# Later layers of a two-layer decoder: steps cut in halves and re-ordered on four engines, and the recurrent input on VectorE

**Trace summary.** How to read it: one execution, slowest core, us unless ns; L and a number is a source line. 1 busy time by engine, 2 the same in 40 slices (tenths; PEclk the granted TensorE clock), 3 DMA queues, 4 the chain that set the end, 5 groups by cost and what they waited for, 6 DMA issues and landing times.

```text
span 427.7 us, 6448 instructions
## 1 busy us (share of the span) xinstructions
PE 386.2 (90%) x2394; PEld 239.7 (56%) x2394; DVE 287.9 (67%) x770; ACT 219.2 (51%) x289; POOL 160.4 (38%) x276
## 2 busy tenths in 40 slices
PE   7969999999999999999968999999769676999992
PEld 6645666666666566565444645664324346667462
DVE  7756668667776877678475444355189985898585
ACT  8636566555655565557324132356797560324530
POOL 5202223332333233365240104402804891487841
PEclk9969999999999999999969999999999886999998
DMA  2553654266668412100000000000000000000002
GB/s 89 154 130 82 213 167 129 104 211 154 156 153 202 157 55 57 57 0 2 2 0 1 2 2 0 0 2 0 1 2 0 1 0 0 2 1 2 0 26 74
DMA packets 16790, 25.51 MB, mean 60 GB/s; under 512 B 2379, under 2 KB 6603, under 8 KB 16760
## 3 DMA queue, kind: packets, MB, share of 16 engines
q1 hardware_dynamic: 16760, 25.10, 21.2%
HBM read 17.76 MB, written 7.34 MB: 59 GB/s over the span
## 4 chain that ended last, share of the span: by engine, by line
PE 69%; DVE 15%; ACT 5%; POOL 4%; issue 3%; DMA 2%; SPq 1%; POOLq 0%; DVEq 0%; ACTq 0%
PE ps L1381 12%; PE ps L1204 10%; PE ps L1389 10%; PE ps L1247 10%; PE ps L1224 9%; PE ps L1400 3%; DVE hid L1033 3%; PE ps L1215 2%; DVE xc L1018 2%; PE ps L1256 2%; PE ps L1232 2%; POOL rstd L407 1%; PE ps L1267 1%; DVE xc L1030 1%; PE ps L1468 1%
## 5 line engine op out<-in xcount | busy, mean ns | idle before, releaser
L586 ACT ACTIVATE probs<-ps 128x1024 f32<-128x1024 f32 x80 | 81.8, 1024 | 65.9 <-PE ps L1224 65.9
L1204 PE MATMUL ps<-km,qm 128*128 128x512 f32 (+3 forms) x256 | 70.6, 375 | 4.8 <-DMA km<-qk_stacks 4.7
L387 POOL TENSOR_SCALAR_AFFINE_SELECT probs<-probs 128x256 f32<-128x256 f32 (+1 forms) x80 | 36.2, 453 | 83.6 <-ACT probs L586 83.5
L1204 PEld LDWEIGHTS ps<-km,qm 128*128 128x128 f32 x256 | 43.2, 197 | 33.9 <-issue 19.9
L1224 PE MATMUL ps<-qm,km 128*128 128x512 f32 (+3 forms) x256 | 59.5, 344 | 1.2 <-DVE negmax L736 0.6
L730 DVE TENSOR_REDUCE negmax<-ps 128x2 f32<-128x1024 f32 x32 | 38.9, 1218 | 20.7 <-PE ps L1209 20.6
L1381 PE MATMUL ps<-tiles,rw 128*128 128x512 f32 x96 | 44.8, 606 | 5.4 <-ACT tiles L631 3.8
L1247 PE MATMUL ps<-probs,vx 128*32 128x256 f32 (+3 forms) x512 | 47.7, 445 | 0.6 <-POOL vx L375 0.4
L1389 PE MATMUL ps<-rw,hid 128*128 128x128 f32 x256 | 34.4, 295 | 6.4 <-DVE hid L1037 4.8
L1224 PEld LDWEIGHTS ps<-qm,km 128*128 128x128 f32 x256 | 38.0, 194 | 3.8 <-DVE negmax L736 1.1
L631 ACT ACTIVATE tiles<-ps 128x512 f32<-128x512 f32 x21 | 12.4, 595 | 52.0 <-PE ps L1256 52.0
(11 more groups left out here) (185 smaller groups left out, 680.6 us busy)
## 6 DMA issues: line engine op xcount, KB each, us to landing
qm<-qk_stacks SPq DMA_DIRECT2D x15, 384.0 KB
qk_stacks<-qk_hi SPq DMA_DIRECT2D x16, 256.0 KB, 4.9
tw_sb<-in_tw SPq DMA_DIRECT2D x8, 512.0 KB, 6.5
km<-qk_stacks SPq DMA_DIRECT2D x60, 48.0 KB
rw<-in_restw SPq DMA_DIRECT2D x4, 664.5 KB, 4.5
qk_stacks<-qk_lo SPq DMA_DIRECT2D x8, 256.0 KB, 5.2
xs<-in_x SPq DMA_DIRECT2D x4, 256.0 KB, 3.7
out<-tiles SPq DMA_DIRECT2D x4, 256.0 KB, 2.3
```

Of the source, the lines that this page charges most:

```text
L387: pool.affine_select(out=v[:, :, 0:P], in_=v[:, :, 0:P], pattern=[[0, n], [1, P]], compare_op=ALU.is_ge, fill=0.0, base=0, channel_multipl ...
L586: act.activation(probs[:, G % 2, u * UNIT:(u + 1) * UNIT].rearrange("p (a n) -> p a n", a=2), bank(2 * slots["keys", G, u], 2), ACT.Exp, s ...
L1204: pe.matmul(s[:, c:c + w], qm[:, n, 0, i * P:(i + 1) * P], km[:, n * HG + j, 0:w], start=(c % 512 == 0), stop=False)
```

**Timings so far.**

| | before |
|---|---|
| median of 3 runs, us | 428.79 (427.16 to 432.68) |
| profiled execution: time / span, us | 429.55 / 427.7 |
| TensorE (PE) busy | 386.2 us, 90% of the span |
| VectorE (DVE) busy | 287.9 us, 67% |
| ScalarE (ACT) busy | 219.2 us, 51% |
| GpSimd (POOL) busy | 160.4 us, 38% |
| mean granted TensorE clock | 0.963 |

**Computes.**

```python
x = x + attention(ln(x))                                  # layer 0
x = x + gelu_expert(ln(x), ctx)                           # XA: gated product with the context
# FFN: weights mixed for each batch from 8 sets, by a gate
g   = (relu(h @ gate_w1.T + gate_b1) @ gate_w2.T + gate_b2).mean(axis=1)
mW1 = W1 + einsum('be,efh->bfh', g, TW1); mW2 = W2 + einsum('be,ehf->bhf', g, TW2)
x   = x + gelu(h @ mW1.T + mb1) @ mW2.T + mb2             # h = ln(x)
# layer 1, recurrent block: r = ln(x), xn = rmsnorm(r)
gate, xc = split(xn @ W_in.T)                             # 256 + 256 columns
xc = causal_conv1d(xc, conv_w, K=4) + conv_b
forget, inp = split(xc @ W_gates.T + b_gates)
alpha = exp(-8 * softplus(forget_base) * sigmoid(forget))
beta  = sqrt(1 - alpha**2 + 1e-6)
h = scan(h[t] = alpha[t] * h[t-1] + beta[t] * sigmoid(inp[t]) * xc[t])
r = r + (gelu(gate) * h) @ W_out.T
x = x + r + (gelu(mgate) * mx) @ W_shrink.T               # mgate, mx = split(rmsnorm(r) @ W_grow.T)
x = x + ln(x) @ W1.T + part2 + b                          # XA2
x = x + layernorm(t + relu(t @ w1 + b1) @ w2 + b2)        # EXPERT, t = ln(x): a last norm LAST
```

**Modification.** Steps of the later layers get a second half with the key `H_OF + step` and a place of its own: the two pairs of the four products of HIDDEN, REC_IN, GATES, GROW and EXPERT_HIDDEN, the token tiles 0, 1 and 2, 3 of FFN_OUT and LAST_VAR, the two mixed weights, the two channels of the convolution, the exponential and the square of DECAY, the recurrent input and the scan, and on GpSimd the root for the norm and the work on the side. All four tables get new places. In `recurrent_input`, VectorE forms (tanh + 1) * xc as one scalar_tensor_tensor over 128x1024; GpSimd's step DECAY (a tensor_scalar and a tensor_tensor over the same tile) is gone. For the recurrent block's norm GpSimd makes the root that the normalisation needs as a step of its own, ahead of the one for the residual. Each engine still runs a fixed list.

```diff
 
                 if k == XA:
                     pool.wait_ge(S["att_var"], b + 1)
+                elif k == REC:
+                    pool.wait_ge(SB["ln_rstd"][b], REC + 1)
                 else:
                     pool.wait_ge(SB["ln_var"][b], k)
                 if k == RMS:
                     pool.tensor_tensor(rstd[:, b, 0:NT], sumsq[:, b, :], halfpow[:, 0:NT], ALU.pow)\
                         .then_inc(SB["ln_rstd"][b], 1)
                     return
-                if k == REC:
-                    pool.tensor_tensor(rstd[:, b, NT:2 * NT], meanvar[:, b, :, 1], halfpow[:, 0:NT], ALU.pow)\
-                        .then_inc(SB["ln_rstd"][b], 1)
                 pool.tensor_scalar(vareps[:, b, 0:NT], meanvar[:, b, :, 1], 1.0, EPS, ALU.mult, ALU.add)\
                     .then_inc(SB["eps_done"][b], 1)
...
+                elif n == REC_VAR and not later:
+                    pool.wait_ge(SB["ln_var"][b], REC)
+                    pool.tensor_tensor(rstd[:, b, NT:2 * NT], meanvar[:, b, :, 1], halfpow[:, 0:NT], ALU.pow)\
+                        .then_inc(SB["ln_rstd"][b], 1)
                 elif n == REC_VAR:
                     norm_rstd(REC, b)
                 elif n == REC_IN:
                         last = pool.tensor_scalar(y[:, b, i, :], xs[:, b, i, :], meanvar[:, b, i, 0:1],
                                                   rstd[:, b, i:i + 1], ALU.subtract, ALU.mult)
                     last.then_inc(S["y_ready"], 1)
-                elif n == DECAY:
-
-                    pool.wait_ge(S["gates_sig"], 4 * b + 4)
-                    pool.wait_ge(S["conv_done"], b + 1)
-                    pool.tensor_scalar(rec[:, b], rec[:, b], 1.0, 1.0, ALU.add, ALU.mult).then_inc(S["sx_half"], 1)
-                    pool.wait_ge(S["sx_half"], b + 1)
-                    pool.tensor_tensor(rec[:, b], rec[:, b], xc[:, b], ALU.mult).then_inc(S["sx_done"], 1)
+                elif n == INNER_SUM and not later:
+                    norm_rstd(RMS, b)
                 elif n == INNER_SUM:
-                    norm_rstd(RMS, b)
-
                     pool.wait_ge(S["hx_done"], b + 1)
                     pool.tensor_tensor(side[:, b], xs[:, b], y[:, b], ALU.add).then_inc(S["hx_side"], 1)
+                elif n == XA2_VAR and not later:
...
+                elif n == REC_IN:
                     for c in range(HC):
 
                         act.wait_ge(S["z_psum"], 4 * b + 3 + c)
                         act.activation(xc[:, b, c, :], bank(2 + c), ACT.Identity, bias=wr("convb")[:, c:c + 1],
                                        scale=wr("convw")[:, c * KCONV + 3:c * KCONV + 4]).then_inc(S["conv0"], 1)
...
                 elif n == GATES:
-                    if b == 0:
+                    if b == 0 and not later:
                         act.wait_ge(S["dve_const"], REC_CONST)
-                    for m in range(4):
+                    for m in pair:
                         act.wait_ge(S["gates_psum"], 4 * b + m + 1)
 
                         act.activation(hid[:, b, m, :], bank(m % 2), ACT.Tanh, scale=0.5,
                                        bias=hbg[:, m:m + 1]).then_inc(S["gates_sig"], 1)
-                elif n == DECAY:
+                elif n == DECAY and not later:
...
+                elif n == DECAY:
                     act.wait_ge(S["alpha_done"], b + 1)
                     act.activation(beta[:, b], alpha[:, b], ACT.Square).then_inc(S["alpha_sq"], 1)
...
+            def convolve(b, c):
+                steps_done()
+                dve.wait_ge(S["conv0"], HC * b + c + 1)
+                for k in range(1, KCONV):
+
+                    last = dve.scalar_tensor_tensor(
+                        xc[:, b, c, k:T], ps[:, 2 + c, 0:T - k],
+                        wr("convw")[:, c * KCONV + 3 - k:c * KCONV + 4 - k], xc[:, b, c, k:T],
+                        ALU.mult, ALU.add)
+                    if k < KCONV - 1 or c < HC - 1:
+                        step(last)
+                    if k < KCONV - 1:
+                        steps_done()
+                if c == HC - 1:
+                    last.then_inc(S["conv_done"], 1)
+
+            def recurrent_input(b):
+                dve.wait_ge(S["gates_sig"], 4 * b + 4)
+                dve.wait_ge(S["conv_done"], b + 1)
+                step(dve.scalar_tensor_tensor(rec[:, b], rec[:, b], 1.0, xc[:, b], ALU.add, ALU.mult))
+                dve.wait_ge(S["beta_done"], b + 1)
+                steps_done()
+                step(dve.tensor_tensor(xc[:, b], rec[:, b], beta[:, b], ALU.mult))
 
             def recurrence(b):
-                dve.wait_ge(S["sx_done"], b + 1)
-                dve.wait_ge(S["beta_done"], b + 1)
-                step(dve.tensor_tensor(xc[:, b], rec[:, b], beta[:, b], ALU.mult))
                 steps_done()
                 for c in range(HC):
                     last = dve.tensor_tensor_scan(rec[:, b, c, :], alpha[:, b, c, :], xc[:, b, c, :],
...
                 elif n == MIX:
-                    mixed_bias(b)
-                    mixed_weights(b)
+                    if later:
+                        mixed_weights(b)
+                    else:
+                        mixed_bias(b)
...
                 elif n == GATES:
-                    convolve(b)
+                    convolve(b, int(later))
                 elif n == SCAN:
-                    recurrence(b)
+                    if later:
+                        recurrence(b)
+                    else:
+                        recurrent_input(b)
...
             def tensor_step(n, b):
-                if n >= T_OF:
+                later = n >= H_OF
+                pair = (2, 3) if later else (0, 1)
+                if later:
+                    n -= H_OF
+                elif n >= T_OF:
                     norm_T(NORM_STEPS.index(n - T_OF), b)
                     return
-                if n in NORM_STEPS:
+                elif n in NORM_STEPS:
                     pe.wait_ge(SB["lnT_ready"][b], NORM_STEPS.index(n) + 1)
...
+                elif n == MIX and not later:
                     pe.wait_ge(S["gmix_ready"], b + 1)
                     if b == 0:
                         pe.wait_ge(S["tw_loaded"], 128)
                     mixed(2, b, tw1_sb).then_inc(S["mix1_psum"], 1)
                     read[2] = (S["mix1_done"], b + 1)
+                elif n == MIX:
                     mixed(3, b, tw2_sb).then_inc(S["mix2_psum"], 1)
                     read[3] = (S["mix2_done"], b + 1)
                 elif n == FFN_OUT:
-                    pe.wait_ge(S["mix2_done"], b + 1)
-                    pe.wait_ge(S["u_ready"], FC * (b + 1))
+                    if not later:
+                        pe.wait_ge(S["mix2_done"], b + 1)
+                        pe.wait_ge(S["u_ready"], FC * (b + 1))
...
                 elif n == GATES:
-                    pe.wait_ge(S["conv_done"], b + 1)
-                    for m in range(4):
+                    if not later:
+                        pe.wait_ge(S["conv_done"], b + 1)
+                    for m in pair:
                         wide(m % 2, *[(wg[:, c, m * P:(m + 1) * P], xc[:, b, c, :]) for c in range(HC)])\
                             .then_inc(S["gates_psum"], 1)
                         read[m % 2] = (S["gates_sig"], 4 * b + m + 1)
...
 LAST_SLOTS = (2, 0, 1, 0, 1)
 
 (SUM, XA_VAR, XA_IN, XA_OUT, FFN_VAR, FFN_IN, GATE_MEAN, MIX, HIDDEN, FFN_OUT, REC_VAR, REC_IN, GATES, DECAY, SCAN, INNER_SUM,
- GROW, SHRINK, XA2_VAR, XA2_OUT, EXPERT_VAR, EXPERT_IN, EXPERT_HIDDEN, LAST_VAR, LAST_OUT) = range(25)
+ GROW, SHRINK, XA2_VAR, XA2_OUT, EXPERT_VAR, EXPERT_IN, EXPERT_HIDDEN, LAST_VAR, LAST_OUT, REC_SIDE, SQUARES) = range(27)
 T_OF = 100
+H_OF = 300
 NORM_STEPS = (XA_IN, FFN_IN, REC_IN, GROW, XA2_OUT, EXPERT_IN)
 
-POOL_STEPS = {SUM: (None, None, None, 0), FFN_VAR: (1, 2, 4, 5), XA_VAR: (None, None, None, 3),
-              REC_VAR: (6, 7, 9, 12), REC_IN: (8, 11, 15, 18), DECAY: (10, 13, 14, 17),
-              INNER_SUM: (16, 19, 20, 22), XA2_VAR: (21, 23, 25, 27), EXPERT_VAR: (24, 28, 29, 32),
-              EXPERT_IN: (26, 30, 31, 33), LAST_VAR: (34, 35, 36, 37)}
-VECTOR_STEPS = {FFN_VAR: (0, 1, 5, 13), FFN_IN: (2, 3, 9, 16), SUM: (None, None, None, 4),
-                GATE_MEAN: (6, 12, 17, 21), XA_IN: (None, None, None, 7), MIX: (8, 14, 18, 24),
-                XA_OUT: (None, None, None, 10), HIDDEN: (11, 15, 20, 27), REC_VAR: (19, 22, 25, 29),
-                REC_IN: (23, 26, 31, 32), GATES: (28, 30, 33, 35), SCAN: (34, 36, 38, 42),
-                INNER_SUM: (37, 40, 41, 47), GROW: (39, 44, 45, 50), SHRINK: (43, 48, 51, 56),
-                XA2_VAR: (46, 52, 54, 59), XA2_OUT: (49, 55, 58, 60), EXPERT_VAR: (53, 61, 62, 65),
-                EXPERT_IN: (57, 63, 64, 66), LAST_VAR: (67, 68, 70, 73), LAST_OUT: (69, 71, 72, 74)}
-SCALAR_STEPS = {T_OF + FFN_IN: (0, 1, 5, 10), FFN_IN: (2, 3, 7, 11), T_OF + XA_IN: (None, None, None, 4),
```

(96 more changed lines are left out.)

**Outcome.** Change in run time: -2.9%.

The kernel after the change takes 416.76 us (median of 4 runs, 414.25 to 419.47) against 428.75 us (4 runs, 427.16 to 432.68): a ratio of 0.9708, 95% interval 0.9617 to 0.9799, so 2.9% faster. The profiled execution took 417.49 us with a span of 415.8 us and a mean granted TensorE clock of 0.976.

A forecast was written before the change was run, and what follows sets the result against it. TensorE was taken to bound the later layers, but not everywhere. Of 17.5 us idle 8 come back, of 6 us of clock 4, from the rest 0: 428.8 - 12 = 417 us, range 407 to 429.

The forecast's parts named there:

- The hole in the recurrent block: TensorE between 300 and 370 us: 17.5 us idle, of which 8 us were expected back.
- The rate of the clock: TensorE at 300 to 370 us: waits cost about 6 us of clock, by pieces of 1.8 us; 4 expected back.
- Halves bridge a pending tanh: Later layers: halves let TensorE and ScalarE alternate between batches while tanh or a convolution is pending; no size given.
- A shorter chain ahead of the scan and a free GpSimd: Recurrent block: chain 2.2 us shorter for each batch, and GpSimd free for the roots of the norms.
- The way to the other side: Convolutions before VectorE's first scan and 6 us more work starve output products: 438 us; slower by over 2% had 0.08.
- VectorE's price: New recurrent-input instruction on VectorE: about 1.5 us each, 4 x 1.5 = 6 us added.

**Why the prediction was right, and where its reasons were not.**

The main cause: in the recurrent block TensorE hardly stands still any more between a batch's gate products while ScalarE is busy with the exponential, square, root and table loads of another batch. The steps cut in halves give it output products and transposes of other batches to do there. Its wait for tanh fell from 5.3 to 0.8 us, the largest single part of the 8.9 us by which its idle time from 300 us on fell; the granted clock of that stretch rose from 0.94 to 0.98, and its matmuls took 4.4 us less. With only the halves of the gates joined again (convolution channels, gate products, tanh) the kernel took 426.80 us instead of 416.76, and tanh held TensorE for 5.5 us. That run also brought back 2.8 us of waiting for the convolution, and it joined the three kinds of halves at once, so how much each counts is not shown. With all halves of the recurrent block joined the kernel took 443.36 us, longer than before the change, with the longest waits for the convolution (7.8 us) and not for tanh (4.2 us).

- **The hole in the recurrent block is what can be closed: right.** The prediction took 17.5 us of idle time at 300 to 370 us as the pool, expected 8 us of it back and 4 us of clock, sum 12, and forecast 417 us. Measured are 8.9 us and 4.4 us, less 1.4 us lost at the end, and 416.76 us. The rate of the clock came from rows: the eight matmuls of two gate products took 3.60 us undisturbed and 5.40 us after a wait. That both terms fit so closely is in part luck: the prediction gives no reason why 8 of 17.5 us should come back and not 4 or 14, and the one saving that it worked out from instructions, a chain shorter by 2.2 us for each batch, is not what closed most of the hole. Of the 17.5 us it named two waits (3.94 and 4.82 us); it did not name those for ScalarE's copies of transposed tiles, which fell from 3.8 to 0.7 us.
- **Halves bridge a pending tanh: right, and the main cause.** The prediction gave it one sentence and no share of the sum of its own.
- **A shorter chain ahead of the scan and a free GpSimd give time: little by themselves.** This was put first. With the VectorE instruction alone in the old order the kernel took 428.58 us against 429.11 (ratio 0.9979, interval 0.9950 to 1.0008): VectorE's 9.64 us wait for GpSimd's root and its 6.21 us wait for ScalarE became one of 15.94 us for ScalarE, and TensorE's waits for tanh (5.3 us) and for the gated scan (4.5 after 4.8 us) stayed. In that trace the last 460 matmuls and the end took 2.1 us less than before, and the unchanged work ahead of them 2.3 us more, so a gain of up to about 2 us is open. Moving that one root ahead in GpSimd's list gave 0.5% (interval 0.1 to 1.0%), and there too VectorE then waited 15.94 us for ScalarE.
- **It seems to count a little more once the order is new.** With the new order and its halves but the recurrent input still on GpSimd the kernel took 420.42 us (ratio 0.9794, interval 0.9738 to 0.9849); the instruction on VectorE is the step from there to 416.76 (0.9617 to 0.9799). The intervals overlap, but the traces differ by as much (3.3 us), and they show where: TensorE's wait for the gated scan is 1.22 us with the instruction on VectorE and 2.90 us without, at the same place, and the 16 matmuls behind it take 2.05 and 3.78 us.
- **The way to the other side: did not come.** The strongest rival put two or three batches' convolutions ahead of the first scan, so that the output products starve (438 us). VectorE's list has three there, but the first scan came at 312.1 us, earlier than before (317.6 us), and TensorE's wait for gated scans fell from 4.8 to 2.5 us.
- **VectorE's price: over-sized.** The prediction doubled the 748 ns of a 510-column instruction to 1.5 us; it took 1.22 us. A better price stood in the trace before: a tensor_tensor over 128x1024 took 1216 ns. The 6 us that it added to VectorE were 4.9, and VectorE's busy time did not rise (287.9 to 288.3 us), as its scans, gatings and scalings got 4.3 us shorter beside a quieter GpSimd.
- **The end: not foreseen.** The stretch behind TensorE's last product grew from 7.6 to 9.0 us. Before, VectorE took up the last batch's sum right after the last product (420.21 us after 420.09). Now the second half of the third batch's last products and both halves of the fourth's follow one another, and VectorE finishes the batch ahead first: it comes to the last sum at 408.35 us, 1.6 us after TensorE's end at 406.78.

That the new order without halves is slower than the old one (445.14 us, ratio 1.0364) was not asked by the prediction; it means that "halves" and "new places" cannot be given shares of their own. What the best order without halves would give is open; it was not tried.

**What to carry to other kernels.**

Where engines run fixed lists, ask which wait ends last and not which is longest: a long wait for one engine may stand in front of another that ends at the same time, and removing the first moves nothing. A step that uses one buffer several times and depends on another engine in between should be cut there, so that the list can hold other work in the gap; less idle time can also give back clock (here 4.4 us of matmul time beside 8.9 us of idle time). Place the pieces anew as well, since an order made for halves can be worse than the old one when they are joined again (445.14 us here, against 429.11).

**What the runs showed of the hardware.**

Some of VectorE's instructions grow when GpSimd runs beside them. Before the change the two scans of a batch took 2.34 us with GpSimd idle, and 5.17 us where GpSimd's tensor_scalar over 128x1024 ran from 326.35 to 327.80 us and its tensor_tensor of that size from 327.89 to 331.03 us; the longest single scan took 3.31 us, the median 1.29 us. ScalarE's and TensorE's instructions of that stretch kept their times. Not every GpSimd instruction does this: beside a tensor_tensor over 128x4 (336.90 to 338.48 us) a pair of scans took 2.47 us.

The Trainium skill's page "SBUF — State Buffer", section "Who interferes with whom", says that a VectorE instruction with two inputs in SBUF contends with a GpSimd instruction that reads SBUF, and its section "Summary: rules for kernel authors" that the second to issue waits until the first has finished. The trace agrees for these two scans: the first ended at 328.88 us, 1.1 us after GpSimd's tensor_scalar, and the second at 332.11 us, 1.1 us after its tensor_tensor, each about the length of one scan. The pair beside the 128x4 tensor_tensor does not show such a wait. No run here took this contention away alone: with GpSimd's two instructions gone and the old order kept, the scans fell from 13.3 to 11.3 us in sum, and the kernel's time moved by no more than its noise.

A scalar_tensor_tensor over 128x1024 with both inputs in SBUF took 1217 ns, as long as a tensor_tensor of that size (1225 ns), so one instruction replaced two of GpSimd (1159 and 2560 ns) at a third of their time.
